# Decoder layer on one core: q W2 formed once in the attention stage, and a cross step in another order

### Which function is being tuned?

```python
cq = einsum('bcd,bqd,d->bcq', c, q, w_cq) + b_cq
s = (c @ w_c + b_c)[:, :, None] + (q @ w_q + b_q)[:, None, :] + cq
a = softmax(s, axis=2)
c2q_att = einsum('bcq,bqd->bcd', a, q)
b_att = softmax(max(s, axis=2), axis=1)
q2c_att = einsum('bc,bcd->bd', b_att, c)[:, None, :]
x = concatenate([c, c2q_att, c * c2q_att, c * q2c_att], axis=-1)
z = x @ W_l.T + b_l          # W1..W4 are the four blocks of W_l.T
```

### What was edited?

q W2 for all 32 x 77 rows of q is made in f32 on TensorE in the last attention tiles (20 jobs of up to 128 rows), copied out by ScalarE, stored to DRAM and read back with the bias row as row 78. In the cross step z is opened by a product of the transposed softmax (with a row of ones) with that matrix. w_q . q is summed in the attention stage by VectorE, and VectorE adds it to the scores in the cross step; u and its split parts, W2's split parts and the ones products fall away. Tilted q is made in five large blocks. The order within a step changes on every engine, and the transposed a takes part of the leaf bank.

```diff
+TAIL_JOBS = {TAIL: (0, 1, 2, 3), TAIL + 1: (4, 5, 6, 7), TAIL + 2: (8, 9, 10), TAIL + 3: (11, 12, 13)}
+LAST_JOBS = range(14, NJ)      # NJ = 20
-END_PRODUCTS = 14
-FILL_PRODUCTS = {"y": 14, "c": 2, "a": 6, "u": 1, "z": 2}
+FILL_PRODUCTS = {"y": 6, "c": 2, "a": 6, "u": 1, "z": 2}
...
+                def weigh_rows(j):                       # attention, TensorE
...
+                    n, block = job_rows(j), j * P // TOK
+                    pe.wait_ge(qT_in[block], 16)
+                    cols = slice(j * P % TOK, j * P % TOK + n)
+                    for k in range(KT):
+                        ins = pe.matmul(job_ps(j), raw_qT(block)[:, k, cols], raw["w2"][:, k, :], start=(k == 0),
+                                        stop=(k == KT - 1))
+                    ins.then_inc(qw_done, 1)
...
                     if T >= TAIL:
+                        jobs = TAIL_JOBS[T]
                         project_v(T + 1, 0)
+                        weigh_rows(jobs[0])
                         project_v(T + 1, 1)
+                        weigh_rows(jobs[1])
                         scores(T + 1)
+                        weigh_rows(jobs[2])
                         project_out(T - 1)
                         if T == NT - 1:
                             fuse_leaves(0)
+                        for j in jobs[3:]:
+                            weigh_rows(j)
                         context(T)
...
                 project_out(NT - 1)
-                for _ in range(END_PRODUCTS):
-                    pe.matmul(vecT_ps[:, 0, 0:P], cst["ones"][:], cst["ones"][:], start=True, stop=True)
+                for j in LAST_JOBS:
+                    weigh_rows(j)
...
+                def qw_out(j):                           # attention, ScalarE
+                    act.wait_ge(qw_done, j + 1)
+                    act.activation(stage(j, j + 1)[0:job_rows(j), 0, :], job_ps(j), ACT.Copy).then_inc(qw_copied, 1)
...
                 store_y(NT - 1)
+                store_qw(NT)
+                for u in range(2):
+                    sp.wait_ge(y_stored[u], 16 * GB * (NT // 2))
+                for b in range(2):
+                    sp.dma_start(cst["c_nat"][b][:], y_rows[b].rearrange("(c p) d -> p c d", p=P)).then_inc(c_in[b], 16)
+                sp.wait_ge(qw_stored, 16 * 7)
...
                 def project(t, ct):                      # cross step, TensorE
-                    three(z_ps[ct], lambda a, k: u_r[u][a][:, k, rows], lambda b, k: w2[b][:, k, :], True, False)
-                    pe.matmul(z_ps[ct], cst["ones_r"][:], cst["bias_r"][:], start=False, stop=False)
...
+                def begin_z(t, ct):
+                    after(pe, aT_copied, t)
...
+                    pe.matmul(z_ps[ct][:, t % 2, :], aT[:, ct * P:(ct + 1) * P], qw[:, t, :], start=True, stop=False)\
+                        .then_inc(aqw_done, 1)
...
                 def scores(t):
-                    pe.matmul(s_ps, cst["ones"][:], q_sum[:].unsqueeze(1).broadcast_to([P, CT, NQ]), start=True, stop=False)
...
-                    if t == L:
-                        turn_y2(t - 1)
-                    if live(t - 2):
-                        turn_leaves(t - 2)
-                    if live(t - 1) and t < L:
+                    if live(t - 1):
                         turn_y2(t - 1)
                     if live(t + 1):
                         attend(t + 1)
+                        begin_z(t + 1, 0)
+                    if live(t - 2):
+                        turn_leaves(t - 2)
                     if live(t):
                         project(t, 1)
...
                     if live(t - 1):
                         gate(t - 1)
+                    if live(t + 1):
+                        begin_z(t + 1, 1)
...
-                        act.activation(u_r[(t + 1) % 2][0][:], c2q_ps[:], ACT.Copy).then_inc(u_hi_done, 1)
-                        dve.tensor_tensor(u_r[v_][1][:], c2q_ps[:], f(u_r[v_][0][:]), ALU.subtract).then_inc(u_lo_done, 1)
...
                 def row_max(t):                          # cross step, VectorE
+                    dve.tensor_tensor(s_ps, s_ps, sq[:, t * NQ:(t + 1) * NQ].unsqueeze(1).broadcast_to([P, CT, NQ]), ALU.add)\
+                        .then_inc(s_full_done, 1)
...
-                    pool.tensor_tensor(q_scaled[:], qT[t % 2][:], vec3[:, 2, :].unsqueeze(2).broadcast_to([P, KT, NQ]),
-                                       ALU.mult).then_inc(q_scaled_done, 1)
-                    pool.tensor_tensor(q_sum[:], q_scaled[:, 0, :], q_scaled[:, 1, :], ALU.add).then_inc(wq_q_done, 1)
```

More of the change, by code:

```diff
@@ L32 @@
 SCORE_SCALE = DH ** -0.5
-LO_ROW = 32
 NCH = 8
@@ L91, in decoder_layer @@
         y_rows = nc.dram_tensor("y_rows", (L, NB, D), F32, kind="Internal").ap()
+        sq_row = nc.dram_tensor("sq_row", (ROWS,), F32, kind="Internal").ap()
+        qw_rows = nc.dram_tensor("qw_rows", (ROWS, D), F32, kind="Internal").ap()
         cst = dict(ident=sb("ident", [P, P]), neg_half=sb("neg_half", [P, 2]))
-        for name in ("w2", "w3", "gate", "leafw"):
+        for name in ("w3", "gate", "leafw"):
             for part in ("hi", "lo"):
@@ L102, in decoder_layer, with attention @@
         cst["ones"] = sb("ones", [P, P])
[L103 to L106, removed]
+        cst["wout_b"] = sb("wout_b", [P, D])
+        cst["q0T"] = sb("q0T", [P, KT, TOK])
+        cst["c_nat"] = [sb(f"c_nat{u}", [P, CT, D]) for u in range(2)]
+        small = (w_cq, b_cq, w_c, b_c, w_q, b_q, Wout_b)
         big = (WlT, fWq, routersT, leafT, WoutT)
         y_stored = [sem(f"y_stored{u}") for u in range(2)]
-        attention(nc, sem, xT, x_rows, Wq, Wkv, Wo, small, big, cst, y_rows, y_stored)
-        cross_and_tree(nc, sem, ctx_in, ctxT, cst, y_rows, y_stored, out)
-def attention(nc, sem, xT, x_rows, Wq, Wkv, Wo, small, big, cst, y_rows, y_stored):
+        q0_in, sq_stored, c_in = sem("q0_in"), sem("sq_stored"), [sem(f"c_in{u}") for u in range(2)]
+        attention(nc, sem, xT, x_rows, Wq, Wkv, Wo, small, big, cst, y_rows, y_stored, ctx_in, qT_all, sq_row, qw_rows,
+                  (q0_in, sq_stored, c_in))
+        cross_and_tree(nc, sem, ctx_in, qT_all, b_l, cst, y_rows, y_stored, sq_row, qw_rows,
+                       (q0_in, c_in), out)
+def attention(nc, sem, xT, x_rows, Wq, Wkv, Wo, small, big, cst, y_rows, y_stored, ctx_in, qT_all, sq_row, qw_rows, early):
+    q0_in, sq_stored, c_in = early
+    q_rows = ctx_in.rearrange("b q d -> (b q) d")
     with ExitStack() as ctx:
@@ L172, in attention, with raw_qT, job_ps, stage @@
         xhi_half, whi_half, xlo_half, wlo_half = sem("xhi_half"), sem("whi_half"), sem("xlo_half"), sem("wlo_half")
-        zeroed, small_in, big_in = sem("zeroed"), sem("small_in"), sem("big_in")
+        wq_in, q_row_in, sq_done = sem("wq_in"), sem("q_row_in"), sem("sq_done")
+        gate_split, w2_in, qw_done, qw_copied, qw_stored = (sem(n) for n in ("gate_split", "w2_in", "qw_done", "qw_copied",
+                                                                             "qw_stored"))
+        qT_in = [q0_in] + [sem(f"raw_qT_in{n}") for n in range(1, QBLOCKS)]
+        small_in, big_in = sem("small_in"), sem("big_in")
         s_pool, fused, fused_hi = sem("pool_setup"), sem("fused"), sem("fused_hi")
-        w23_in, w23_hi, w23_lo = sem("w23_in"), sem("w23_hi"), sem("w23_lo")
+        w3_in, w3_hi_done, w3_lo_done = sem("w3_in"), sem("w3_hi_done"), sem("w3_lo_done")
         leaf_in, leaf_sd_done = sem("leaf_in"), sem("leaf_sd_done")
-        POOL_START, POOL_ONES = 5, 4
-        w_cq, b_cq, w_c, b_c, w_q, b_q, b_l, Wout_b = small
+        POOL_ONES = 4
+        w_cq, b_cq, w_c, b_c, w_q, b_q, Wout_b = small
         WlT, fWq, routersT, leafT, WoutT = big
+        def raw_qT(n):
+            if n == 0:
+                return cst["q0T"][:]
+            if n == QBLOCKS - 1:
+                return kT[0][:, HC - KT:HC, 0:ROWS - n * TOK]
+            return qT[0][:, n * KT:(n + 1) * KT, :]
+        def job_ps(j):
+            bank = JOB_BANK[j]
+            whole = proj_ps[bank][:, 0:D] if bank < BANKS else score_ps[:, bank - BANKS, 0:D]
+            return whole[0:job_rows(j), :]
+        STAGED = (0, KT * 3, KT * 4, KT * 6, NJ)
+        def stage(lo, hi):
+            part = [n for n in range(4) if STAGED[n] <= lo < STAGED[n + 1]][0]
+            rows = slice(lo - STAGED[part], hi - STAGED[part])
+            if part == 0:
+                return kT[0][:, rows, D:2 * D]
+            if part == 1:
+                return x_cols[:, rows, D:2 * D]
+            home = (qT[0][:, KT:2 * KT, :], qT[1][:, 0:2 * KT, :])[part - 2]
+            return home.rearrange("p c (a d) -> p (c a) d", d=D)[:, rows, :]
         def chunk(n):
@@ L211, in store_y, with store_qw @@
                             .then_inc(y_stored[T % 2], 16)
+                def store_qw(T):
+                    first, end = STORES[T]
+                    sp.wait_ge(qw_copied, end)
+                    full = end - (end == NJ)
```

(162 more changed lines are left out.)

197 lines of the change are left out of this document (99 added, 98 removed).

### Where does the old version spend its time?

One profiled execution on the slowest core, in us unless ns is written; L12 is line 12 of the kernel. 1 busy time (PEld: TensorE's weight loads), 2 busy tenths in 40 slices (PEclk: granted clock), 3 DMA queues, 4 the chain that ended last, 5 costly groups with the idle time before them and its releaser, 6 DMA issues. The chain is left out here.

```text
span 1304.6 us, 44648 instructions
## 1 busy us (share of the span) xinstructions
PE 1274.3 (98%) x19188; PEld 1122.8 (86%) x19188; DVE 878.5 (67%) x2035; ACT 601.8 (46%) x1309; POOL 456.2 (35%) x481
## 2 busy tenths in 40 slices
PE   9999999999999999999999999998899999999996
PEld 7888888888888888888888888887799999999995
DVE  5666666666666666666666666685377777777776
ACT  5323322323333233232323322221788888888882
POOL 0021220211211111111102111011478888888885
PEclk9999999999999999999999999999899999999997
DMA  6001111011010111111011010112101222222111
GB/s 202 11 18 39 47 35 43 19 36 41 19 38 23 35 30 31 35 27 34 21 41 34 23 39 18 27 44 60 36 29 57 64 64 65 65 64 64 58 48 41
DMA packets 57545, 56.16 MB, mean 43 GB/s; under 512 B 9315, under 2 KB 51718, under 8 KB 57350
## 3 DMA queue, kind: packets, MB, share of 16 engines
q1 hardware_dynamic: 57062, 52.80, 14.0%
q10 hardware_dynamic: 288, 0.52, 0.1%
HBM read 36.51 MB, written 16.78 MB: 41 GB/s over the span
## 5 line engine op out<-in xcount | busy, mean ns | idle before, releaser
L700 POOL TENSOR_TENSOR prob<-prob,rowinv 128x512 f32<-128x512 f32 x64 | 67.4, 1054 | 511.9 <-DVE rowinv L572 511.9
L290 PE MATMUL proj_ps<-xT_hi,w_hi 128*128 128x512 f32 x512 | 208.4, 407 | 0.7 <-DVE qT L544 0.6
L579 DVE STREAM_TRANSPOSE probT<-prob 32x512 f32<-32x512 f32 x256 | 180.0, 703 | 40.3 <-POOL prob L700 37.7
L290 PE MATMUL proj_ps<-xT_hi,w_lo 128*128 128x512 f32 x512 | 201.0, 393 | 0.0
L290 PE MATMUL proj_ps<-xT_lo,w_hi 128*128 128x512 f32 x512 | 200.5, 392 | 0.0
L375 PE MATMUL o_ps<-wo_hi,vecT_hi 128*128 128x256 f32 x512 | 143.4, 280 | 2.8 <-DVE vecT_lo L638 2.8
L475 ACT ACTIVATE prob<-prob 128x512 f32<-128x512 f32 x64 | 40.4, 632 | 222.8 <-DVE prob L563 222.8
L375 PE MATMUL o_ps<-wo_hi,vecT_lo 128*128 128x256 f32 x512 | 143.1, 280 | 0.0
L375 PE MATMUL o_ps<-wo_lo,vecT_hi 128*128 128x256 f32 x512 | 142.8, 279 | 0.0
L505 ACT ACTIVATE vecT_hi<-vecT_ps 128x1024 fp32r<-128x1024 f32 x64 | 65.7, 1027 | 119.2 <-PE vecT_ps L359 118.9
L558 DVE TENSOR_REDUCE rowmax<-score_ps 128x16 f32<-128x512 f32 x64 | 44.3, 692 | 111.2 <-PE score_ps L344 111.1
(11 more groups left out here) (177 smaller groups left out, 3341.4 us busy)
## 6 DMA issues: line engine op xcount, KB each, us to landing
x_res<-in_x_rows_dram SPq DMA_DIRECT2D x64, 128.0 KB, 2.1
y_rows<-y_nat SPq DMA_DIRECT2D x256, 32.0 KB, 1.6
c_nat<-y_rows SPq DMA_DIRECT2D x32, 256.0 KB, 3.0
out_dram<-y SPq DMA_DIRECT2D x64, 128.0 KB, 1.8
x_cols<-in_xT_dram SPq DMA_DIRECT2D x15, 512.0 KB, 3.8
cqT<-in_ctxT_dram SPq DMA_DIRECT2D x32, 77.0 KB, 2.7
q_nat<-in_ctx_dram SPq DMA_DIRECT2D x32, 77.0 KB
qT<-in_L_attn_Wkv_dram SPq DMA_DIRECT2D x2, 512.0 KB, 7.4
```

What stands on the lines that cost most here:

```text
L290: ins = pe.matmul(dst[:], w[:, j, k, cols], t[:, k, :], start=(m == 0), stop=(m == 5))
L579: ins = dve.transpose(probT[b * L:(b + 1) * L, :, (b % 2) * L:(b % 2 + 1) * L], prob[b * L:(b + 1) * L, :, :])
L700: pool.tensor_tensor(prob[:], prob[:], rowinv[:].unsqueeze(2).broadcast_to([P, NH, L]), ALU.mult).then_inc(prob_done, 1)
```

### How fast was the old version?

| | |
|---|---|
| time, median of 3 | 1302.95 us (1302.22 to 1303.36) |
| the profiled execution: its time, its span | 1306.51 us, 1304.6 us |
| mean granted clock of TensorE | 0.992 |
| busy share PE, DVE, ACT, POOL | 98%, 67%, 46%, 35% |

### What was expected?

The prediction took TensorE to bound the cross step, repeating every 11.31 us. It summed 1303 - 29 (shorter steps) + 13 (q W2 jobs, storing and reloading) = 1287 us, with 1277 to 1301 in 8 of 10 cases.

### What happened to the run time?

Run time stayed within half a per cent, down by 0.35%.

| | before | after |
|---|---|---|
| time, median of 6 | 1303.62 us (1302.22 to 1305.21) | 1299.68 us (1297.11 to 1301.08) |
| ratio | | 0.9965 (0.9955 to 0.9975) |
| the profiled execution: its time, its span | 1306.51 us, 1304.6 us | 1297.11 us, 1295.3 us |

The change is faster by 3.9 us, a quarter of the 16 us forecast. In a second set of runs (first experiment) the same pair of kernels stood 7.9 us apart. The two profiled executions are 9.3 us apart in span, more than either pair of medians: the one of before took longer than all six timed ones, the one of after is the fastest of six.

What follows compares the result with a forecast made beforehand.

Steps and rivals of the forecast that it cites:

- TensorE is the limit of the cross step: Cross step: TensorE bounds it, net 1.04 us less, 10.27 us, taken as 10.4 us; 29 us gained in all.
- The other engines stay under TensorE: Cross step: GpSimd loses two operations, ScalarE one pass, VectorE swaps for a smaller add, all under TensorE's 10.27 us.
- Fourteen jobs in the last four attention tiles: Last four attention tiles: fourteen q W2 jobs of 0.9 us, 12.6 us, gaps absorb about 3, cost 9 to 10 us.
- Six jobs behind the last tile: After the last attention tile: six q W2 jobs, 5.4 us, replace fillers of about 3 us, cost 2 us.
- storing and reloading q W2: Around the cross step's start: moving 2.5 MB beside c and q may hold the first steps, cost 2 us.
- Strongest way to the other side: Cross step: the longer chain sets 11.2 us a step, only 3 us come back, 1313 us; slower given 0.09.

Runs made afterwards that it cites:

- first experiment: The changed kernel run once more with no edit, against the kernel before on the same chip: 1298.59 us against 1306.49 us, ratio 0.9948.

### Why the prediction came out wrong in size

The forecast was 1287 us, 16 us faster; measured were 3.9 us in one set of runs and 7.9 us in another. The direction was right, the size was not. The main cause: the blocks of q for the new jobs (the products of q with W2, 128 rows each, on TensorE) are issued to DMA behind the store of an attention tile's rows, and TensorE waits for them, 6.14 us in the trace. With these loads alone issued one store earlier the kernel took 1293.0 us instead of 1298.6 on the same chip, 5.6 us less and 13.5 us under the kernel before.

Point by point:

- "TensorE is the limit of the cross step, and a step falls from 11.31 to 10.27, say 10.4 us." Right. Steps took 10.20 us, except the first two (9.13 and 11.36 us, the second with a wait of 1.93 us for c) and four of 10.9 to 11.3 us in which ScalarE also tilts a block of q (scales and shifts it); the mean over 31 steps was 10.33 us. From the first product of the attended context to the end the trace is 33.2 us shorter, where 29 were forecast; 31.1 us of it lie in the 31 steps and 2.1 us behind them.
- "The other engines stay under TensorE." Right for plain steps. With a tilt of 1.5 us ahead of the copy of the transposed softmax (aT), ScalarE becomes the limit: TensorE waited 0.96 us there. With the tilts on VectorE the time stayed (1292.1 against 1293.0 us, overlapping ranges), because they stood ahead of another link of the same chain.
- "Fourteen jobs in the last four attention tiles cost 12.6 us, of which gaps absorb 3, so 9 to 10 us." This step failed. Those tiles grew by 17.4 us in the trace. The work itself was priced well: with the loads on time they grew by 9.5 us (48.45 against 38.98). What the sum had no term for was the operand, the blocks of q: 6.14 us idle until the first of them landed, and then some 4 us at a granted clock of 0.52, near the lower level of 1.2 GHz, in which matmuls started 0.43 us apart instead of 0.23. I had counted the jobs' matmuls and the gaps, and had not followed SyncE's program, in which the loads stand behind a store that waits for VectorE. The Trainium skill, "TensorE: Matmul & The Clock Gate", section "What's actually happening", says that the array's clock passes at one of two rates, 1.2 GHz when it has been idle and 2.4 GHz when busy. The trace agrees: 0.52 granted right behind the idle stretch, and 1.00 in the same stretch when the load was early.
- "Six jobs behind the last tile add 2 us, storing and reloading q W2 2 us." Too small. The stretch from the last tile's context to the first product of the attended context grew by 5.5 us, before anything that happens in the steps. The six jobs ran for 5.5 us where fillers had run for 3.3. Then TensorE stood idle for 6.03 us, where before it had stood 1.59 us, run fillers for 3.4 us, and stood 1.19 us for c. In that idle time SyncE issued the last stores of q W2 (until 926.85 us) and two loads of c (until 929.14 us) and then waited 1.4 us for a store of q W2 to land, before the stage could change. The granted clock was 0.50 from 929.19 to 936.01 us, where it had been 1.00 in this whole stretch before. Halving the work of all jobs took 1.6 us off this stretch, where six halves are 2.6 us, as the idle time grew to 7.30 us. No run changed these stores, or the smaller number of fillers, alone. In the first steps, SyncE issues the load of c behind 4.1 MB of q W2 and q, and TensorE waited 1.93 us for c. With these loads spread over later steps the wait was gone and the kernel took 1289.5 instead of 1293.1 us, 3.6 us less. That the wait explains the 3.6 us is not shown: in the two traces the second stage took 354.4 us with the loads spread and 354.1 us without, and the difference between these executions lay ahead of the last tiles, in a pause of TensorE near 750 us (see what stays open). The Trainium skill, "DMA: Bandwidth & Descriptors", section "Issuing engines are not separate DMA queues", has it that transfers run on the same 16 DMA engines whichever engine starts them; a trace of the kernel with early loads fits, with 247 GB/s moved and a DMA share of 0.95 from 930 to 945 us, just ahead of the 4.6 us wait for c. No run here issued them from another engine.
- "Strongest way to the other side: the longer chain sets the period at 11.2 us." It did not happen, except in the four steps with a tilt.

The sum as measured in the traces: +1.0 us before the last tiles, +17.4 in them, +5.5 at the seam, -33.2 in the second stage, -9.3 in all. With the loads of q for the jobs issued early and the large loads of the second stage spread, the kernel is 16.2 us faster than before (1289.53 against 1305.76 us), the size that was forecast, from a sum that had no term for the late blocks of q and 2 us for storing and reloading q W2. That match rests partly on errors that cancel: the second stage gave 4.2 us more than forecast, and the stretch ahead of the last tiles and the seam took 2.5 us more.

What stays open: the two medians, 3.9 and 7.9 us, differ, and the profiled executions by 9.3. Two things vary between executions. The wait for c was 1.93 and 2.62 us in two traces of the changed kernel, and 4.59 and 1.67 us with early loads. And in all seven traces of kernels with the change TensorE pauses near 750 us, in or just behind the context product of tile 51, for 0.68 to 4.89 us, while the trace before has no pause there. The 0.96 us ahead of the last tiles fell there (0.69 us idle in that trace). The pause of 4.89 us, in a trace with early loads, was followed by 3.4 us at a granted clock of 0.50; the last four tiles began 6.1 us later in it than in the trace with the loads of the second stage spread as well. The traces name no cause. What the change adds shortly before is the store of the summed w_q.q, 9.5 KB in elements of 4 bytes, issued at 736 us; no run tested whether it matters. So a part of the miss beyond the late load lies where the prediction had no step at all, and its size in the medians is not known.

### What carries over to other kernels?

When work is moved into a gap, price its operands as well as its instructions: find where the load stands in the issuing engine's program and what the instruction ahead of it waits for. A load behind a store that waits for the tile's last result lands a tile late, and on TensorE the idle time is paid a second time in clock. Around a change of stages, issuing the small transfers of the first steps ahead of large ones that are needed later took TensorE's wait for them away here; how much of the 3.6 us gained is due to that stays open.

### What did the runs show of the hardware?

SyncE does not pass its issues on for free when much is under way: four load instructions of q held it for 10.14 us behind a 2.1 MB load in the changed kernel, where the four blocks in the attention tail took 1.46 us for three and 0.53 us for the fourth. ScalarE, 86% busy in the steps (43.03 of 50 us from 1000 us on), was already the limit with 1.5 us of work added to one step, since its idle time lay in waits inside the chain and not at the place of the new work.
